# FP4 feed-forward of a four-layer model: GpSimd does the last three rounding operations of the rows, before the scaling of the gated values, with two sets of scratch for the rows

### What is the reference?

```python
BLOCK = 16
_GRID = jnp.array([0.0, 0.5, 1.0, 1.5, 2.0, 3.0, 4.0, 6.0], dtype=jnp.float32)
_MID = jnp.array([0.25, 0.75, 1.25, 1.75, 2.5, 3.5, 5.0], dtype=jnp.float32)

def fp4_quant_dequant(x):
    xb = x.reshape(shape[:-1] + (shape[-1] // BLOCK, BLOCK))
    scale = jnp.max(jnp.abs(xb), axis=-1, keepdims=True) / 6.0
    scale = jnp.maximum(scale, jnp.float32(1e-12))
    xn = xb / scale
    idx = jnp.searchsorted(_MID, jnp.abs(xn))
    q = _GRID[idx] * jnp.sign(xn) * scale
    return q.reshape(shape)

def fp4_linear(x, w):
    return jnp.einsum('bsk,nk->bsn', fp4_quant_dequant(x), fp4_quant_dequant(w))
...
# y = fp4_linear(silu(fp4_linear(xn, w_gate)) * fp4_linear(xn, w_up), w_down)
# 2048 rows of 256, hidden width 704
```

### What does the change do?

The paired rounding on VectorE now ends for the rows after step 7 (`LEFT_STEPS`); the add and subtract that round, and the scaling, are done by GpSimd in `round_on_pool`. GpSimd takes the rows of tile n+2 before the scaling of the hidden values of tile n, where it took them behind it. The rows' scratch (maximum, scale, reciprocal, `a`, `mg`) has two sets, used by turns, and each job counts its steps on a semaphore of its own. The rounding of the weights in an earlier stage keeps its ten steps on VectorE.

```diff
--- before.py
+++ after.py
...
-    def quantise(dve, jobs, done, base):
-        J = len(jobs)
+    LEFT_STEPS = 7
+    def quantise(dve, jobs):
...
-        for dst, src, n, (am, sc, rc, a, mg), result, before in jobs:
+        for (dst, src, n, (am, sc, rc, a, mg), result, before), done, base, rounded in jobs:
...
-            parts.append((am[:, 0:nb], sc[:, 0:nb], rc[:, 0:nb], a[:, 0:n], mg[:, 0:n], v3(src), v3(dst), result, before))
-        def after(j, step):
-            dve.wait_ge(done, base + J * (step - 1) + j + 1)
-        for am, sc, rc, a, mg, src, dst, result, before in parts:
+            parts.append((am[:, 0:nb], sc[:, 0:nb], rc[:, 0:nb], a[:, 0:n], mg[:, 0:n], v3(src), v3(dst), result, before, done, base, rounded))
+        to_round = [part for part in parts if part[-1]]
+        def after(done, base, step):
+            dve.wait_ge(done, base + step)
+        for am, sc, rc, a, mg, src, dst, result, before, done, base, rounded in parts:
+            if not rounded and positive(before - 1):
+                dve.wait_ge(result, before - 1)
             nc.vector.tensor_reduce(am, src, AX_X, ALU.max, apply_absolute_value=True).then_inc(done, 1)
-        for j, (am, sc, rc, a, mg, src, dst, result, before) in enumerate(parts):
-            after(j, 1)
+        for am, sc, rc, a, mg, src, dst, result, before, done, base, rounded in parts:
+            after(done, base, 1)
             nc.vector.tensor_scalar(rc, am, SIXTH_UP, 1e-12, ALU.mult, ALU.max).then_inc(done, 1)
-        for am, sc, rc, a, mg, src, dst, result, before in parts:
-            if before is not None and positive(before):
+        for am, sc, rc, a, mg, src, dst, result, before, done, base, rounded in parts:
+            if rounded and before is not None and positive(before):
                 dve.wait_ge(result, before)
             nc.vector.tensor_scalar(sc, am, SIXTH, 1e-12, ALU.mult, ALU.max).then_inc(done, 1)
-        for j, (am, sc, rc, a, mg, src, dst, result, before) in enumerate(parts):
-            after(j, 2)
+        for am, sc, rc, a, mg, src, dst, result, before, done, base, rounded in parts:
+            after(done, base, 2)
             nc.vector.reciprocal(rc, rc).then_inc(done, 1)
-        for j, (am, sc, rc, a, mg, src, dst, result, before) in enumerate(parts):
-            after(j, 4)
+        for am, sc, rc, a, mg, src, dst, result, before, done, base, rounded in parts:
+            after(done, base, 4)
             nc.vector.tensor_tensor(v3(a), src, bcast(rc, 2, FP4_BLOCK), ALU.mult).then_inc(done, 1)
-        for j, (am, sc, rc, a, mg, src, dst, result, before) in enumerate(parts):
-            after(j, 5)
+        for am, sc, rc, a, mg, src, dst, result, before, done, base, rounded in parts:
+            after(done, base, 5)
             nc.vector.tensor_scalar(mg.bitcast(U32), a.bitcast(U32), EXPONENT, None, ALU.bitwise_and).then_inc(done, 1)
-        for j, (am, sc, rc, a, mg, src, dst, result, before) in enumerate(parts):
-            after(j, 6)
+        for am, sc, rc, a, mg, src, dst, result, before, done, base, rounded in parts:
+            after(done, base, 6)
             nc.vector.tensor_scalar(mg, mg, 1.0, HALVES_OF_ONE, ALU.max, ALU.mult).then_inc(done, 1)
-        for j, (am, sc, rc, a, mg, src, dst, result, before) in enumerate(parts):
-            after(j, 7)
+        for am, sc, rc, a, mg, src, dst, result, before, done, base, rounded in to_round:
+            after(done, base, 7)
             nc.vector.tensor_tensor(a, a, mg, ALU.add).then_inc(done, 1)
-        for j, (am, sc, rc, a, mg, src, dst, result, before) in enumerate(parts):
-            after(j, 8)
+        for am, sc, rc, a, mg, src, dst, result, before, done, base, rounded in to_round:
+            after(done, base, 8)
             nc.vector.tensor_tensor(a, a, mg, ALU.subtract).then_inc(done, 1)
-        for j, (am, sc, rc, a, mg, src, dst, result, before) in enumerate(parts):
+        for am, sc, rc, a, mg, src, dst, result, before, done, base, rounded in to_round:
             if before is None:
-                after(j, 9)
+                after(done, base, 9)
                 nc.vector.tensor_tensor(dst, v3(a), bcast(sc, 2, FP4_BLOCK), ALU.mult).then_inc(result, 1)
+    def round_on_pool(pool, job, scales, count, free, rounding):
+        dst, src, n, (am, sc, rc, a, mg), result, before = job
+        v3 = lambda ap: ap.rearrange("p (b i) -> p b i", i=FP4_BLOCK)
+        base = before * 2
+        pool.wait_ge(scales, count)
+        nc.gpsimd.tensor_tensor(a, a, mg, ALU.add).then_inc(rounding, 1)
+        pool.wait_ge(rounding, base + 1)
+        nc.gpsimd.tensor_tensor(a, a, mg, ALU.subtract).then_inc(rounding, 1)
+        pool.wait_ge(rounding, base + 2)
+        if free is not None:
+            pool.wait_ge(*free)
+        nc.gpsimd.tensor_tensor(v3(dst), v3(a), bcast(sc[:, 0:n // FP4_BLOCK], 2, FP4_BLOCK), ALU.mult).then_inc(result, 1)
     def scale_rounded(pool, job, steps, count, free):
...
-            quantise(dve, [(chunk, chunk, D, self.bufs, self.quantised, None)], self.steps, i * QUANT_STEPS)
+            quantise(dve, [((chunk, chunk, D, [b[:] for b in self.bufs], self.quantised, None), self.steps, i * QUANT_STEPS, True)])
...
-            x_bufs, h_bufs = quantise_buffers(tmp, D), quantise_buffers(tmp, F)
+            h_bufs = [b[:] for b in quantise_buffers(tmp, F)]
+            x_scales = [[tmp(f"x_{n}{j}", [P, D // FP4_BLOCK])[:] for n in ("am", "sc", "rc")] for j in range(2)]
+            x_rounded = [[tmp(f"x_{n}{j}", [P, D])[:] for n in ("a", "mg")] for j in range(2)]
...
-            x_steps, h_steps, both_steps, x_quant, x_turned, x_copied, tail_made, gate_made, up_made, sg_tail, sg_done, h_done, h_quant, \
+            x_steps, h_steps, x_rounding, x_quant, x_turned, x_copied, tail_made, gate_made, up_made, sg_tail, sg_done, h_done, h_quant, \
...
-                    "xs", "hs", "bs", "xq", "xt", "xc", "tail", "gate", "up", "sgt", "sg", "h", "hq", "ft", "fc", "y", "ya"))
+                    "xs", "hs", "xr", "xq", "xt", "xc", "tail", "gate", "up", "sgt", "sg", "h", "hq", "ft", "fc", "y", "ya"))
...
             def rows_job(n):
-                return (xq[:], xn[:, n, :], D, x_bufs, x_quant, n)
+                return (xq[:], xn[:, n, :], D, x_scales[n % 2] + x_rounded[n % 2], x_quant, n)
...
-                    def rows(n, steps, count):
-                        scale_rounded(pool, rows_job(n), steps, count, (x_turned, n) if n else None)
-                    def hidden(n, steps, count):
-                        scale_rounded(pool, hidden_job(n), steps, count, (h_turned, n * NG) if n else None)
+                    def rows(n):
+                        round_on_pool(pool, rows_job(n), x_steps, (n + 1) * LEFT_STEPS, (x_turned, n) if n else None, x_rounding)
+                    def hidden(n):
+                        scale_rounded(pool, hidden_job(n), h_steps, (n + 1) * QUANT_STEPS, (h_turned, n * NG) if n else None)
...
-                        rows(n, x_steps, (n + 1) * QUANT_STEPS)
+                        rows(n)
...
                     for n in range(T - 2):
-                        hidden(n, both_steps, (n + 1) * 2 * QUANT_STEPS - 1)
-                        rows(n + 2, both_steps, (n + 1) * 2 * QUANT_STEPS)
+                        rows(n + 2)
+                        hidden(n)
...
                     for n in (T - 2, T - 1):
-                        hidden(n, h_steps, (n - T + 3) * QUANT_STEPS)
+                        hidden(n)
...
-                        quantise(dve, [rows_job(n)], x_steps, n * QUANT_STEPS)
+                        quantise(dve, [(rows_job(n), x_steps, n * LEFT_STEPS, False)])
                     for n in range(T):
...
-                            quantise(dve, [hidden_job(n), rows_job(n + 2)], both_steps, n * 2 * QUANT_STEPS)
+                            quantise(dve, [(hidden_job(n), h_steps, n * QUANT_STEPS, True),
+                                           (rows_job(n + 2), x_steps, (n + 2) * LEFT_STEPS, False)])
...
-                            quantise(dve, [hidden_job(n)], h_steps, (n - T + 2) * QUANT_STEPS)
+                            quantise(dve, [(hidden_job(n), h_steps, n * QUANT_STEPS, True)])
```

### What does the profiler show before the change?

One profiled execution on the slowest core, in us unless ns is written; L12 is line 12 of the kernel. 1 busy time (PEld: TensorE's weight loads), 2 busy tenths in 40 slices (PEclk: granted clock), 3 DMA queues, 4 the chain that ended last, 5 costly groups with the idle time before them and its releaser, 6 DMA issues. The chain is left out here.

```text
span 1702.0 us, 33505 instructions
## 1 busy us (share of the span) xinstructions
PE 1483.9 (87%) x11960; PEld 1123.9 (66%) x11961; DVE 945.4 (56%) x2428; ACT 536.4 (32%) x1143; POOL 472.2 (28%) x517
## 2 busy tenths in 40 slices
PE   5887899999979986799988999668888888899995
PEld 3664799999967853455545555346566665699995
DVE  4556244444438967766646533589986466322221
ACT  2331111111137745455532256233331333011010
POOL 0102344444410002111112232423111010466663
PEclk9999999999988998899998999879999999999998
DMA  4209777777720005434305122210000005588885
GB/s 145 47 2 294 237 209 233 210 231 209 230 60 1 2 2 160 136 88 113 89 23 184 38 87 83 70 31 19 1 1 1 1 2 192 165 244 236 232 241 148
DMA packets 127860, 199.85 MB, mean 117 GB/s; under 512 B 20224, under 2 KB 77312, under 8 KB 127552
## 3 DMA queue, kind: packets, MB, share of 16 engines
q1 hardware_dynamic: 107104, 169.15, 30.6%
q0 software_dynamic: 20640, 29.16, 8.3%
HBM read 165.71 MB, written 34.64 MB: 118 GB/s over the span
## 5 line engine op out<-in xcount | busy, mean ns | idle before, releaser
L1576 DVE TENSOR_REDUCE l1a_nm<-l1a_sc 128x1 f32<-128x512 f32 (+3 forms) x256 | 107.2, 483 | 53.6 <-PE l1a_sc L1712 53.6
L2454 ACT ACTIVATE e0b_sg<-e0b_gp 128x640 f32<-128x640 f32 x78 | 33.5, 481 | 263.3 <-PE e0b_gp L2394 263.3
L2367 POOL DMA_INDIRECT y_sum<-e0b_yb,e_token x39 | 63.2, 1620 | 140.4 <-DVE e0b_yb L2481 137.4
L2454 ACT ACTIVATE e3b_sg<-e3b_gp 128x512 f32<-128x512 f32 x39 | 23.3, 598 | 191.9 <-PE e3b_gp L2394 191.9
L2367 POOL DMA_INDIRECT y_sum<-e3b_yb,e_token x39 | 62.7, 1608 | 61.7 <-DVE e3b_yb L2481 58.7
L1710 PE MATMUL l1a_sc<-l_stack_k,l_stack_q 128*128 128x512 bf16 (+3 forms) x256 | 58.9, 308 | 17.0 <-PEq L1354 15.1
L1710 PEld LDWEIGHTS l1a_sc<-l_stack_k,l_stack_q 128*128 128x128 bf16 x256 | 25.3, 99 | 61.0 <-issue 27.0
L2473 DVE TENSOR_TENSOR e0b_hT<-e0b_up,e0b_sg 128x640 f32<-128x640 f32 x39 | 32.2, 825 | 57.8 <-PE e0b_up L2394 57.8
L2762 POOL TENSOR_TENSOR f_hq<-f_q,f_q 128x704 f32<-128x704 f32 x16 | 22.9, 1433 | 136.4 <-DVE f_q L2749 136.4
L1246 DVE TENSOR_REDUCE a_nm<-a_sc 128x8 f32<-128x512 f32 x64 | 39.7, 684 | 37.1 <-PE a_sc L1096 37.1
L1471 POOL TENSOR_TENSOR xn<-xn 128x512 f32<-128x512 f32 x8 | 10.1, 1269 | 177.7 <-DVE xn L1439 177.7
(11 more groups left out here) (638 smaller groups left out, 4054.3 us busy)
## 6 DMA issues: line engine op xcount, KB each, us to landing
e3k_wgu<-in_L_ffn_W SPq DMA_DIRECT2D x40, 512.0 KB
e3b_wgu<-in_L_ffn_W SPq DMA_DIRECT2D x38, 512.0 KB, 4.9
e0k_wgu<-in_L_ffn_gate_proj SPq DMA_DIRECT2D x20, 704.0 KB, 4.2
e0k_wgu<-in_L_ffn_up_proj SPq DMA_DIRECT2D x20, 704.0 KB, 5.5
e0b_wgu<-in_L_ffn_gate_proj SPq DMA_DIRECT2D x19, 704.0 KB, 4.3
e0b_wgu<-in_L_ffn_up_proj SPq DMA_DIRECT2D x19, 704.0 KB, 5.6
x_rows<-xn SPq DMA_DIRECT2D x3, 2048.0 KB, 8.3
l_parts<-l1p_split SPq DMA_DIRECT2D x16, 384.0 KB, 3.1
```

The source lines that it names most:

```text
L1576: nc.vector.tensor_reduce(nm[:, g % 2, q, i:i + 1], sc[q], AX_X, ALU.max, negate=True).then_inc(max_done, 1)
L2367: pool.indirect_dma_start(y_sum, bass.IndirectOffsetOnAxis(ap=token[:, n:n + 1], axis=0), yb[n % 2][:], None, compute_op=ALU.add).then_inc ...
L2454: last = nc.scalar.activation(sg[rows, chunks, :], gp[rows, chunks, :], ACT.Silu)
```

### How long did it take before?

| what | value |
|---|---|
| median of 3 executions | 1708.04 us (1708.02 to 1709.73) |
| the profiled execution: its own time | 1703.92 us |
| span of its profile | 1702.0 us |
| TensorE, VectorE, ScalarE, GpSimd busy over the span | 87%, 56%, 32%, 28% |
| the stage, 1112 to 1300 us: TensorE, VectorE, ScalarE, GpSimd busy | 155.9, 163.8, 59.3, 43.2 of 188 us |
| 1135 to 1150 us: TensorE, VectorE busy, granted clock | 8.4 and 14.6 of 15 us, 0.77 |
| 1180 to 1195 us | 12.6 and 14.8 of 15 us, 1.00 |
| 1240 to 1255 us | 11.1 and 10.8 of 15 us, 0.77 |
| 1270 to 1285 us | 14.3 and 13.5 of 15 us, 1.00 |

### What was expected?

VectorE and TensorE were taken to set the pace by turns. Some eight VectorE-paced tiles at 0.53 us gave 4.2 us less, with nothing won elsewhere and the start even: 1704.0 us, range 1700.5 to 1708.5.

### Did it help?

The edit hardly moved the run time (-0.2%).

The changed kernel takes 1704.67 us (median of 22 executions), the kernel before 1707.62 us (also 22). The ratio is 0.998, with a 95% interval of 0.9971 to 0.9988: 2 to 5 us less. The span of its profile is 1700.0 us.

What follows compares the result with a forecast made beforehand.

Steps and rivals of the forecast that it cites:

- VectorE's relief: In each of 14 pairs, two 256-column operations leave VectorE: 0.5 to 0.55 us less per pair.
- Some eight tiles are paced by VectorE: In the stage's tiles, VectorE sets the pace in some eight, giving 8 x 0.53 = 4.2 us.
- The rival, mutual slowing of the two engines: Tensor operations side by side slow 20% or more; hidden scaling ends 1 us later, about 1712 us; chance of slower 0.11.
- the hidden values come no later: On GpSimd, three operations need some 2 us, ending at 1200.2 us, just where the hidden scaling begins now.
- In the other tiles nothing is won: In tiles not paced by VectorE, where TensorE is the slower one, the change gains nothing.
- the rows come sooner: On GpSimd, the rows come about 1.5 us sooner in each pair.
- The stage's start, called even: At the stage's start, first rows come about 0.5 us later on GpSimd, VectorE is free sooner; counted as even.

### Why the time fell by what was forecast, and where the forecast's steps missed

The forecast was 4.0 us less than 1708.0, as VectorE's relief in eight tiles; measured were 2 to 5 us less (ratio 0.998). The size and the side came out, but not by that route: the relief came to a quarter of what was forecast, and two gains that the forecast did not count made up for it. That the sum agrees is luck.

**The main cause.** The kernel is faster mainly because of where GpSimd's work now lies in time, and less because VectorE has less to do. With both parts of the change the kernel measured 0.998 and 0.9976 of the time before; with only the new order on GpSimd 0.9962 (1699.54 us); with only the two operations moved and the old order kept 1.0011 (1709.91 us). Without the order there is no gain. Two profiles with the same granted clock, one of each kernel, differ by 4.3 us over the stage's tiles (171.8 for 167.5 us). Of it 2.6 us lie in tiles 0 to 6, most of which VectorE paces: 0.9 us by the shorter pairs, and 1.7 us behind the pairs, most of it because VectorE's operations there meet less of GpSimd's reading. Another 1.3 us lie in the last four periods, 1.2 of them in the two in which TensorE waits for the rows: the rows are there 0.7 us sooner. With only the order changed, the last periods gained 2.1 us, so that part is shown to come from the rows' earlier scaling. The same run left tiles 0 to 6 where they were (76.8 us), so the order by itself does not bring the 1.7 us. The 0.9 and 1.7 us are read from the timelines, not isolated by a run.

**VectorE's relief, said to be 0.5 to 0.55 us a pair: this step failed.** It was 0.14 us (7.36 to 7.22 us from `f_h` to the pair's end). The two operations taken from VectorE were worth what was said, since with the rows' add and subtract left out on both engines and GpSimd silent during the pair (1698.08 us) it was 0.54 us, and tiles 0 to 6 took 3.7 us less. What took 0.40 us of it back is the contention: VectorE's 704-column subtract took 1.30 us for 0.89, because it waited for GpSimd's add, which reads SBUF as it does; GpSimd's add and subtract took 1.3 us for the 0.72 they take undisturbed. With two fills in their place, which read nothing (1700.47 us), the subtract took 0.89 us again. The Trainium skill states this as a rule, in SBUF — State Buffer, section Who interferes with whom: a VectorE instruction with two SBUF inputs contends with a GpSimd instruction that reads SBUF and not with one that only writes. In the section SBUF: two separate sides it adds that the one that starts first has the shared ports for its whole instruction and the other is blocked. The trace agrees: the operations end 0.59, 0.75 and 0.59 us after one another, in turns, and a fill of 0.41 us under VectorE's add costs neither. An operation that came second ended somewhat sooner behind the first than its own time alone, 0.59 us for 0.72 and 0.75 for 0.89, so some 0.13 us of it passed under the other.

**"Some eight tiles are paced by VectorE" was too many.** In the kernel before VectorE works without a wait from `f_h` to `f_h` in tiles 0, 2, 3 and 4; it waits 0.8 us in tile 1 and 3.1 us in tile 5. So it paces about five tiles.

**The rival, mutual slowing of the two engines, came true, but not its price.** It was to make the hidden values 1 us late and TensorE's tiles with them, for 1712 us. The slowing came, and far over the 20% named (46% for VectorE's subtract, some 80% for GpSimd's add); in tile 6 the hidden scaling began 8.55 us behind `f_h` where it was 7.25, so 1.3 us later. TensorE waited for it only once in the stage, 1.1 us, as it turns those values behind the down product. What the slowing did cost was most of the relief, by making VectorE's subtract wait. The step that said the hidden values come no later missed by the same 1.3 us: GpSimd's three operations took 3.35 us with their waits, not 2.

**"In the other tiles nothing is won" failed.** The rows ended 8.6 us behind `f_h` instead of 9.3, 0.7 us sooner (1.5 were forecast, though the forecast's own times, GpSimd done with the rows at 1200.2 us and before at 1202.2, make 2.0), and tiles 12 to 13 and 14 to 15 fell from 9.8 to 9.25 us each. In the profile before, TensorE waited for the rows 4 times, 4.8 us in all, and two of these waits, 1.5 and 1.4 us, lie in just those tiles, as this line of its timeline shows for tile 12; in the changed kernel they are 0.8 us each. The forecast had the rows come sooner but left that wait out of its sum.

```profile
1270.73 0.44 PE L3209 MATMUL f_hx<-consts,f_xq 128*128 128x128 f32 x2 [1.51 <-POOL f_xq L2762]
```

**The first tiles won more than their pairs.** In tile 2, VectorE's two gathered additions took 2.04 us before, in the shadow of GpSimd's scaling of the hidden values and the rows, and 1.37 us after; the timelines of before and of the changed kernel:

```profile
1163.92 1.44 POOL L2762 TENSOR_TENSOR f_hq<-f_q,f_q 128x704 f32<-128x704 f32 x1 [8.13 <-DVE f_q L2749]
...
1164.36 2.04 DVE L3042 SCALAR_TENSOR_TENSOR x<-inner,e_wt,x 128x256 f32<-128x256 f32 x2
```

```profile
1165.96 1.37 DVE L3052 SCALAR_TENSOR_TENSOR x<-inner,e_wt,x 128x256 f32<-128x256 f32 x2
...
1166.37 0.68 POOL L2761 TENSOR_TENSOR f_xq<-f_x_a,f_x_sc 128x256 f32<-128x256 f32 x1
1167.01 1.56 POOL L2770 TENSOR_TENSOR f_hq<-f_q,f_q 128x704 f32<-128x704 f32 x1
```

Before, the addition begins under the long read of GpSimd and waits for it. After, GpSimd has the short scaling of the rows there, and the long one waits behind VectorE. The gain of that tile, 0.8 us, is these 0.67 us and the pair's 0.14. In the same way the additions of tiles 0 and 4 give 0.2 and 0.5 us. The remaining 0.4 us lie in tile 1, where the first shift of the normalisation took 0.48 us for 1.14 and VectorE's wait of 0.8 us for TensorE went; that the one brought the other is not shown.

**The stage's start, called even,** took 25.0 and 25.2 us before and 25.4 and 25.2 after: even.

**What stays open.** By the timed medians GpSimd's order alone, on the kernel before, did at least as well as the whole change: 1699.54 us, ratio 0.9962, against ratios of 0.998 and 0.9976 for the change, which was timed twice. By the tiles it did less: over the thirteen periods without 6 to 7 and 8 to 9, whose length goes with the clock, it gained 1.9 us and the change 4.1. So no timed run shows that moving the two operations adds anything to the new order; only the timelines do. VectorE's relief alone (the rows' add and subtract left out on both engines, hidden values first) gives a like picture: 8.4 us by the median, 4.3 us by the tiles. The clock explains a part. Over all timed executions the mean granted clock was 0.949 with the order alone and 0.950 with the relief alone, against 0.947 before and changed, and between the two levels of the clock those two periods together differ by 3.3 us. Why these two kernels ran at the higher clock more often, and whether a kernel's layout decides it, is not shown.

### What carries over to other kernels?

Work moved from VectorE to GpSimd is worth its time only where GpSimd's reads do not fall under VectorE's operations with two SBUF inputs: 0.54 us a pair were on offer here and 0.14 came. Before a move, list what VectorE does in the very microseconds in which GpSimd would run, behind it too: even an operation on 4 elements of each partition took 1.35 us instead of 0.48 when a read of GpSimd began just before it. And look for the consumer that waits for GpSimd now: here the order of its two jobs alone gave the last tiles 2.1 us, and the whole change 1.3. When a change is made of two, try each alone: here the order alone measured no slower than both together, and the move alone gained nothing.

### What did the runs show of the hardware?

- VectorE's and GpSimd's float32 operations with SBUF inputs ran in turns when they met: in one tile the four operations ended 0.88, 0.59, 0.75 and 0.59 us after one another, where the 704-column subtract alone takes 0.89 and GpSimd's 256-column add alone 0.72.
- GpSimd's fill of 128 x 368 took 0.41 us, also under VectorE's add of 0.88 us.
- After nearly the same idle time of TensorE (5.94 us in the first profile of before, 5.93 us in the second) the granted clock from tile 6 to 7 was 0.95 in one and 0.80 in the other, and that tile took 8.9 or 10.5 us. One profile of a kernel is not enough to read 1.5 us off a single tile.
